# z2's aggregation behind the whole product for p0 and p1, and p1's second copy ahead of z2's layer

### What is the reference?

```python
# block 0: h = relu(layernorm(x)), then per graph
Xw = h @ Wv + bv
e = leaky_relu(sj[:, None, :] + si[:, :, None] + ab[0], 0.2)    # sj, si: Xw @ halves of aw
alpha = A * exp(e);  transition = alpha / (alpha.sum(-1) + 1e-12)
H = 0; Xk = h
for k in range(3):
    H = H + Xk @ Wk[k] + bk[k]
    Xk = transition @ Xk
x = x + relu(H)
# block 1: h = relu(layernorm(x))
h = relu(adj @ (h @ W1) + b1)
h = relu(adj @ (h @ W2) + b2)
x = x + (adj @ (h @ W3) + b3)
```

### What does the change do?

TensorE runs z2's aggregation after both chunks of the second graph's p0 and p1, and no longer between them. ScalarE copies the second graph's p1 before z2's layer result, and no longer after it. No instruction is added or removed.

```diff
@@ scalar engine, one(i, k)
                 if a is not None:
                     aT_high(a, k)
+                if a is not None:
+                    p1_copy(a, k, 1)
                 if c is not None:
                     layer_result(1, c)
-                if a is not None:
-                    p1_copy(a, k, 1)
@@ tensor engine, one(i, k)
                 if a is not None:
                     p01_product(a, k, 0)
                     p01_product(a, k, 1, (0,))
-                if c is not None:
-                    z2_product(c, kc)
                 if first(i):
                     turn_h(1, 1)
                 if a is not None:
                     p01_product(a, k, 1, (1,))
+                if c is not None:
+                    z2_product(c, kc)
+                if a is not None:
                     ap_product(a, k)
```

### What did one profiled run look like?

One profiled execution on the slowest core, in us unless ns is written; L12 is line 12 of the kernel. 1 busy time (PEld: TensorE's weight loads), 2 busy tenths in 40 slices (PEclk: granted clock), 3 DMA queues, 4 the chain that ended last, 5 costly groups with the idle time before them and its releaser, 6 DMA issues.

```text
span 829.8 us, 22542 instructions
## 1 busy us (share of the span) xinstructions
PE 813.2 (98%) x6971; PEld 807.4 (97%) x6971; DVE 712.3 (86%) x2019; ACT 691.2 (83%) x1674; POOL 536.2 (65%) x588
## 2 busy tenths in 40 slices
PE   7899999999999999999999999999999999999997
PEld 6799999999999999999999999999999999999996
DVE  4998988988988888988988988988988988988876
ACT  4688888888888888888888888888888888888774
POOL 3376776766776766766766765776776776766752
PEclk9999999999999999999999999999999999999999
DMA  8143343443343344343343443343343343343201
GB/s 197 27 115 87 101 102 83 104 102 87 102 101 89 99 101 90 100 101 90 100 100 87 103 100 86 100 103 87 101 102 88 100 102 88 100 101 84 65 26 40
DMA packets 245087, 77.64 MB, mean 94 GB/s; under 512 B 202340, under 2 KB 237032, under 8 KB 244968
## 3 DMA queue, kind: packets, MB, share of 16 engines
q1 hardware_dynamic: 243880, 75.16, 37.9%
q10 hardware_dynamic: 1088, 1.05, 0.4%
HBM read 43.39 MB, written 32.77 MB: 92 GB/s over the span
## 4 chain that ended last, share of the span: by engine, by line
PE 91%; DVE 2%; ACT 2%; issue 2%; POOL 1%; DMA 1%; ACTq 0%; DVEq 0%; POOLq 0%
PE bank L1304 41%; PE bank_p L1304 36%; PE bank_turned L1304 7%; PE bank_T L1304 5%; PE bank_T L1323 2%; DMA w_raw<-in_L_gnn_Wk 1%; ACT h L660 0%; POOL y__lo L445 0%; DVE stats L853 0%; POOL w_p_lo L475 0%; DVE y_lo L847 0%; ACT y_hi L652 0%; DVE hb L982 0%; ACT aT_hi L640 0%; POOL rstd L436 0%
## 5 line engine op out<-in xcount | busy, mean ns | idle before, releaser
L445 POOL TENSOR_TENSOR y__lo<-y_full,y__hi 128x256 fp32r<-128x256 f32 x252 | 207.2, 843 | 168.6 <-ACT y_full L700 168.6
L1304 PE MATMUL bank_p<-w_p_hi,h0T_hi 128*128 128x256 f32 (+1 forms) x768 | 176.9, 296 | 2.3 <-POOL w_p_lo L475 2.1
L1304 PE MATMUL bank_p<-w_p_lo,h0T_hi 128*128 128x256 f32 (+1 forms) x768 | 165.9, 281 | 0.0
L436 POOL TENSOR_TENSOR rstd<-veps,minus_half 128x2 f32<-128x2 f32 x127 | 88.8, 700 | 97.8 <-DVE veps L870 97.6
L700 ACT ACTIVATE y__hi<-bank,bias_col 128x256 fp32r<-128x256 f32 x252 | 119.6, 475 | 28.8 <-PE bank L1304 28.7
L1304 PE MATMUL bank_p<-w_p_hi,h0T_lo 128*128 128x256 f32 (+1 forms) x768 | 142.4, 281 | 0.0
L1304 PEld LDWEIGHTS bank_p<-w_p_hi,h0T_hi 128*128 128x128 f32 x768 | 126.0, 190 | 3.0 <-POOL w_p_lo L475 1.7
L1304 PEld LDWEIGHTS bank_p<-w_p_lo,h0T_hi 128*128 128x128 f32 x768 | 127.7, 190 | 0.0
L1304 PE MATMUL bank<-w_gcn_hi,y__hi 128*128 128x256 f32 x500 | 127.1, 290 | 0.3 <-ACT y_full L700 0.3
L1304 PE MATMUL bank<-w_gcn_lo,y__hi 128*128 128x256 f32 x500 | 120.8, 277 | 0.0
L700 ACT ACTIVATE y_full<-bank,bias_col 128x256 f32<-128x256 f32 x252 | 119.9, 477 | 0.0
(11 more groups left out here) (183 smaller groups left out, 2234.4 us busy)
## 6 DMA issues: line engine op xcount, KB each, us to landing
x_in<-in_x SPq DMA_DIRECT2D x64, 256.0 KB, 3.0
x_new<-x_out SPq DMA_DIRECT2D x63, 256.0 KB, 2.2
h_rows<-h SPq DMA_DIRECT2D x61, 256.0 KB, 2.0
h_blocks<-h_rows SPq DMA_DIRECT2D x244, 64.0 KB, 2.5
adj_blocks<-in_adj SPq DMA_DIRECT2D x256, 32.0 KB, 2.1
w_raw<-in_L_gnn_Wk ACTq DMA_DIRECT2D x3, 256.0 KB, 6.9
w_raw<-in_L_gnn_W SPq DMA_DIRECT2D x3, 256.0 KB, 4.2
wv_raw<-in_L_gnn_Wv ACTq DMA_DIRECT2D x1, 256.0 KB, 3.8
```

What stands on the lines that cost most here:

```text
L436: pool.tensor_tensor(rstd[n][k % 2][:], veps[n][k % 2][:], minus_half[:], ALU.pow)\
L445: pool.tensor_tensor(y[n][1][:, c], y_full[n][:, c], plain(y[n][0][:, c]), ALU.subtract)\
L1304: return pe.matmul(dst, stationary, moving, start=start, stop=stop, skip_group_check=True)
```

### How long did it take before?

| what | value |
|---|---|
| time, median of 3 | 829.97 us (829.95 to 830.22) |
| the profiled execution: its time, its span | 831.62 us, 829.8 us |
| TensorE matmuls busy | 813.2 us, 98% |
| VectorE busy | 712.3 us, 86% |
| ScalarE busy | 691.2 us, 83% |
| GpSimd busy | 536.2 us, 65% |
| granted TensorE clock, mean | 0.998 of full |
| chain that ended last | PE 91%, DVE 2%, ACT 2%, issue 2% |

### What did the forecast say?

The prediction took TensorE, busy for 98% of the span, as the limit; a 0.27 us stall in each of 61 rounds with a z2 made 16.5 us, so 846.5 us, with a range of 839 to 853 us.

### Did it help?

Slower: a run takes 1.6% more time than it did.

The changed kernel took 843.43 us (843.2 to 844.65, five runs) against 830.11 us before: 1.0162 times as long, 95% interval 1.0147 to 1.0177, or 13.3 us more. The profiled execution took 843.47 us, with a span of 841.7 us at a granted clock of 0.998, the same clock as before.

The account below looks back on a forecast made before the run.

Parts of the forecast that it names:

- no time to win on TensorE: TensorE around z2: the fp32 block still costs 0.81 us in its later place, so nothing is gained there.
- a stall where layer three's low part waits for GpSimd: Layer three's low-part weight load: GpSimd's subtractions move by 0.69 us to 408.15, so TensorE stalls 0.27 us a round.
- The way to the other side: GpSimd's low part lands some 0.27 us earlier, the stall vanishes, time stays at 830 us; chance 0.07 for within 0.2%.
- the load at 408.25 against 407.98: Weight load of layer three's low part: can start at 408.25, stood at 407.98 before, a 0.27 us stall.
- the hand-over from GpSimd to TensorE: Between GpSimd's low part, done at 408.15, and TensorE's weight load: taken as 0.1 us.
- The rest of ScalarE's work is late by about 0.4 us and should fit into what slack it and VectorE have: ScalarE's other work in the round: about 0.4 us late, expected to fit ScalarE's and VectorE's slack.

### Why was the prediction right, and where it missed?

**That it would be slower, and by what.** Forecast: no time to win on TensorE, since z2's block costs the same in either place, and a stall where layer three's low part waits for GpSimd. Right. The cause of the measured 13.3 us is that z2's result comes about 0.7 us later in the round (its first load is 1.60 us ahead of that of m, the next aggregation, 409.77 against 411.37, and was 2.31 us ahead, 403.84 against 406.15), so ScalarE's layer result, which was already taken right at z2's end, starts later too, and what hangs on it reaches TensorE too late: a round takes 12.66 us instead of 12.43. Two runs isolate it. With z2's move on TensorE alone, and ScalarE's order as it was, the kernel took 850.0 us, so ScalarE's half of the change is not what costs; with both orders as before and only GpSimd's low part made 0.82 us late by a repeated subtraction, it took 855.3 us. The way to the other side, that the low part lands 0.27 us earlier than the rows give and the stall vanishes, did not come: the load stands 0.05 us behind the end of GpSimd's subtraction in the changed kernel.

**The size.** Forecast: the load at 408.25 against 407.98, 0.27 us a round, 16.5 us, 846.5 us. Measured: 0.25 us at that place, 0.23 us in the round, 843.4 us. The term that was too large is the hand-over from GpSimd to TensorE: 0.1 us was taken, and the changed kernel shows 0.05 us (413.39 to 413.44). That leaves 0.22 us for the round. At the stall itself 0.25 us are seen, because the products around z2 became 0.03 us shorter, and TensorE then waits that much longer for the same low part.

**"The rest of ScalarE's work is late by about 0.4 us and should fit into what slack it and VectorE have."** The lateness is about right: m's high part, the next in the chain, starts 0.34 us later against m's first load. That it fits is the step that failed, though the total hides it. When layer three's wait for GpSimd was split by chunk, so that the first chunk's products ran while the second chunk was still being cut, the kernel still took 843.8 us: y1's low part, cut by VectorE (y_lo in the traces), was late for the product with the attention. When that product took the two matmuls that need only high parts ahead of its wait, the time fell to 837.4 us, and then the low part of s3, the product of layer three, held z3 up for 0.11 us. So at least three hand-overs had lost their slack. Worked out from the changed kernel's own trace, with the stall of 0.24 us taken away, their loads would be held by 0.24 us, 0.20 us (y_lo's end at 415.18 + 0.05, against 415.27 - 0.24) and 0.12 us (s3's low part's end at 415.78 + 0.05, against 415.95 - 0.24). TensorE paid for the largest of them only, since a stall at one gives the others that time. That the forecast of one stall gave nearly the right total is luck to this extent: y_lo had only 0.04 us left before it would have set the time. The step gave the work no sum of its own and no room for longer instructions, and VectorE's became longer. Timeline of before, then of after:

```profile
407.48 1.31 POOL L463 TENSOR_TENSOR h0T_lo<-h0T_full,h0T_hi 128x512 fp32r<-128x512 f32 x1
...
408.65 0.69 DVE L847 TENSOR_TENSOR y_lo<-y_full,y_hi 128x512 fp32r<-128x512 f32 x1
```

```profile
413.33 1.29 POOL L463 TENSOR_TENSOR h0T_lo<-h0T_full,h0T_hi 128x512 fp32r<-128x512 f32 x1
...
414.19 0.99 DVE L847 TENSOR_TENSOR y_lo<-y_full,y_hi 128x512 fp32r<-128x512 f32 x1
```

In both, the subtraction ends about 0.55 us after GpSimd's h0T_lo does: 409.34 against 408.79 before, 415.18 against 414.62 after. Before, it starts 0.14 us ahead of that end and takes 0.69 us, as it also does beside an idle GpSimd; after, it starts 0.43 us ahead of it and takes 0.99 us. Measured from m's first weight load (406.15 before, 411.37 after), y_lo starts 0.32 us later in the changed round and ends 0.62 us later. With its duration of before, 0.69 us, it would have ended at 414.88, ahead of the 415.03 at which its load was due without the first stall (an estimate from these rows). So the later start alone did fit, and the longer instruction did not. In the changed kernel as it is this costs nothing more, since the first stall covers it; it is what kept the kernel at 843.8 us once that stall was gone.

**What the pieces say of the change.** ScalarE's half is a repair of a damage that z2's move does: it brings the late kernel from 850.0 to 843.4 us. Put into the kernel before by itself it cost 30 us (860.7 us), because ScalarE then waits for p1 with a finished z2 behind it.

**What stays open.** No kernel with z2 late came all the way back to 830 us. In the 837.4 us that were reached, a round takes 12.56 us, 0.13 us over the 12.43 of before. The wait at z3 makes up most of it (0.11 us in the round shown, 0.09 in the median). Besides, the products behind layer three's low part take 0.07 to 0.08 us longer in the two runs at 843.8 and 837.4 us, without a wait in the trace; what causes this is open. With only the split wait, and an operation of ScalarE and one of GpSimd moved to other places in their orders, the kernel took 855.0 us: that made two new stalls, of 0.24 us at the product of the attention with p and 0.20 us at z3. Relieving z3's wait in the same way was not tried: z3 writes the PSUM bank that VectorE still reads for s3's low part.

### What carries over to other kernels?

Where TensorE is full, moving a block later on it gained nothing here by itself; ask which engine takes its result at once, and follow that chain to the next place where TensorE needs it. Look at every product behind it, not at the first that stalls: a stall hides others up to its size, and taking it away may then show no gain at all, as when layer three's wait was split (843.8 against 843.4 us). When start times shift, check which VectorE and GpSimd instructions come to lie side by side, for their durations shift too.

### What did the runs show of the hardware?

VectorE's instructions with both inputs in SBUF became longer when GpSimd was already at work on a subtraction or a sum; those with an input in PSUM did not. Groups of VectorE over the whole span of after (instructions, then busy us and mean ns):

```profile
L993 DVE SCALAR_TENSOR_TENSOR x<-hb,x_in 128x512 f32<-128x512 f32 x63 | 71.9, 1141 | 2.2
L847 DVE TENSOR_TENSOR y_lo<-y_full,y_hi 128x512 fp32r<-128x512 f32 (+1 forms) x65 | 62.5, 963 | 1.2 <-ACT y_hi L652 1.1
...
L847 DVE TENSOR_TENSOR m_lo<-bank_turned,m_hi 128x512 fp32r<-128x512 f32 x63 | 43.6, 691 | 22.0 <-ACT m_hi L668 21.8
```

Before, their means were 709, 704 and 692 ns. The first grew because it now starts 0.62 us ahead of the end of GpSimd's two y__lo and ends 0.55 us after it, as in this round of after:

```profile
403.90 1.43 POOL L445 TENSOR_TENSOR y__lo<-y_full,y__hi 128x256 fp32r<-128x256 f32 x2 [0.24 <-ACT y_full L700]
...
404.71 1.17 DVE L993 SCALAR_TENSOR_TENSOR x<-hb,x_in 128x512 f32<-128x512 f32 x1
```

Before, GpSimd was the one that took longer: its two y__lo took 1.90 us there (from 411.08), and VectorE's instruction, started at 411.69 while they ran, its ordinary 0.69 us. The mean of y__lo fell from 843 to 740 ns with the change. The Trainium skill, in "SBUF — State Buffer", states under "Who interferes with whom" that a VectorE instruction with two SBUF inputs contends with a GpSimd instruction that reads SBUF, and under "Summary: rules for kernel authors" that of these two the second one to issue is blocked until the first finishes. By that rule the waiting instruction ends a fixed time after the other's end, and the traces agree for 128x512: 0.55 us in the round above, 0.56 us for y_lo after the change, and 0.55 us in the run with the repeated subtraction, where y_lo took 1.42 us (444.90 to 446.32, GpSimd's end at 445.77). Before the change y_lo began only 0.14 us ahead of GpSimd's end and took its ordinary 0.69 us.

The hand-over to a weight load took 0.05 us in every round shown, from GpSimd (413.39 to 413.44) as from VectorE (451.88 to 451.93 in the run at 837.4 us). From ScalarE to GpSimd it took 0.13 us before the change (405.89 to 406.02) and 0.14 us after it (411.81 to 411.95).
